# Stacks of q and k by way of DRAM: two transfers out and four back, in place of sixteen inside SBUF

**Trace summary.** The page is one execution under the profiler, slowest core; times in us unless marked ns, Lnnn a source line. Parts: engine busy times, 40 slices in busy tenths (PEclk is TensorE's granted clock), DMA queues, the critical chain, the costliest instruction groups (busy, mean ns, idle before and its releaser), DMA issues.

```text
span 2962.2 us, 85189 instructions
## 1 busy us (share of the span) xinstructions
PE 2847.3 (96%) x30272; PEld 2274.6 (77%) x30272; DVE 1979.7 (67%) x3601; ACT 2088.7 (71%) x3716; POOL 392.2 (13%) x492
## 2 busy tenths in 40 slices
PE   6999999999999999999999999999999999999998
PEld 5888777887778877788777887778777787777875
DVE  5667766777566775677756776567765677656774
ACT  4777766777667775677756777667775677757774
POOL 1101300113001130001200022001220012200000
PEclk9999999999999999999999999999999999999999
DMA  7432432324332243333432334422343223432321
GB/s 240 130 83 74 121 111 80 85 73 119 113 86 78 74 119 114 84 79 82 114 111 80 78 85 112 117 78 72 92 132 98 76 71 94 137 88 58 80 66 44
DMA packets 235501, 283.41 MB, mean 96 GB/s; under 512 B 38544, under 2 KB 133904, under 8 KB 234288
## 3 DMA queue, kind: packets, MB, share of 16 engines
q1 hardware_dynamic: 235056, 277.63, 33.8%
HBM read 120.19 MB, written 23.07 MB: 48 GB/s over the span
## 4 chain that ended last, share of the span: by engine, by line
PE 79%; issue 8%; ACT 5%; SPq 4%; POOL 2%; DVE 2%; DMA 1%; ACTq 0%; DVEq 0%; POOLq 0%
PE blockT L532 23%; PE side L498 16%; PE o_acc L548 15%; PE scores L573 15%; PE side L514 6%; SPq L357 3%; ACT probs L693 2%; PE side L509 1%; ACT probsT L658 1%; PE scores L514 1%; POOL hT_lo L943 1%; PE side L502 1%; ACT v_sb L650 1%; ACT raw L644 1%; DMA q_stack<-part_lo 0%
## 5 line engine op out<-in xcount | busy, mean ns | idle before, releaser
L851 DVE CUSTOM_DVE_ANT_0 scores<-scores,adj_sb 128x1024 f32<-128x1024 f32 x1024 | 1259.1, 1230 | 792.7 <-PE scores L573 779.7
L693 ACT ACTIVATE probs<-scores,neg_max 128x1024 f32<-128x1024 f32 x1024 | 1143.4, 1117 | 192.2 <-DVE neg_max L851 150.5
L532 PEld LDWEIGHTS blockT<-ident,probs 128*128 128x128 f32 x8192 | 978.8, 141 | 273.9 <-issue 61.8
L532 PE MATMUL blockT<-ident,probs 128*128 128x128 f32 x8192 | 1178.8, 274 | 7.4 <-ACT probsT L658 4.5
L658 ACT ACTIVATE probsT<-blockT 128x512 f32<-128x512 f32 x1280 | 762.6, 600 | 559.6 <-PE blockT L532 535.5
L573 PE MATMUL scores<-k_stack,q_stack 128*128 128x512 f32 x2048 | 728.5, 437 | 36.1 <-ACT probs L693 27.7
L498 PE MATMUL side<-hT_hi,w_part 128*128 128x512 f32 x1488 | 638.3, 434 | 5.0 <-DVE rT L753 3.6
L861 DVE COPY probsT<-blockT 128x512 f32<-128x512 f32 x768 | 526.5, 686 | 116.8 <-PE blockT L532 98.8
L548 PE MATMUL o_acc<-probsT,v_sb 128*32 128x128 f32 x16384 | 501.1, 274 | 0.2 <-ACT probsT L658 0.2
L548 PEld LDWEIGHTS o_acc<-probsT,v_sb 128*32 128x32 f32 x16384 | 432.3, 110 | 43.6 <-issue 43.0
L573 PEld LDWEIGHTS scores<-k_stack,q_stack 128*128 128x128 f32 x2048 | 335.8, 189 | 164.6 <-issue 71.8
(11 more groups left out here) (66 smaller groups left out, 859.3 us busy)
## 6 DMA issues: line engine op xcount, KB each, us to landing
xbuf<-in_x SPq DMA_DIRECT2D x128, 256.0 KB, 3.3
adj_sb<-in_adj SPq DMA_DIRECT2D x64, 512.0 KB, 4.5
k_stack<-part_hi SPq DMA_DIRECT2D x504, 64.0 KB, 2.0
k_stack<-part_lo SPq DMA_DIRECT2D x504, 64.0 KB, 2.0
q_stack<-part_hi SPq DMA_DIRECT2D x504, 64.0 KB, 2.0
q_stack<-part_lo SPq DMA_DIRECT2D x504, 64.0 KB, 2.0
out<-xbuf SPq DMA_DIRECT2D x64, 256.0 KB, 2.0
w_part<-wk_split SPq DMA_DIRECT2D x31, 512.0 KB, 5.0
```

The costliest lines, as they stand in the source:

```text
L532: last = nc.tensor.transpose(blockT[:, half_of, n * P:(n + 1) * P], probs[:, step % RING, mi * P:(mi + 1) * P], ident[:, :])
L693: nc.scalar.activation(probs[:, s % RING, :], scores[:, s % 2, :], ACT.Exp, bias=neg_max[:, g % 2, t * J + j:t * J + j + 1], scale=-1.0, a ...
L851: nc.vector.tensor_tensor_reduce(out=scores[:, s % 2, :], in0=scores[:, s % 2, :], in1=adj_sb[:, t, :], scale=-2.0, scalar=BIG, op0=ALU.ad ...
```

**Starting point.**

| what | before |
|---|---|
| median of three runs | 2963.72 us |
| profiled execution, its own time | 2964.05 us |
| its span | 2962.2 us |
| TensorE matmul (PE) busy | 2847.3 us, 96% |
| TensorE weight load (PEld) busy | 2274.6 us, 77% |
| ScalarE (ACT) busy | 2088.7 us, 71% |
| VectorE (DVE) busy | 1979.7 us, 67% |
| GpSimd (POOL) busy | 392.2 us, 13% |
| DMA, share of 16 engines of the main queue | 33.8% |
| mean granted TensorE clock | 0.996 |
| stack transfers from part_hi and part_lo | 4 x 504, 64.0 KB each, 2.0 us to landing |

**Task.**

```python
# x (8, 1024, 512), adj (8, 1024, 1024), weights (512, 512); 16 heads of 32 columns
h = jnp.maximum(_layernorm(x, axis=-1), 0.0)
# inside: _L0_gnn_ref(h, adj, adj, Wq, Wk, Wv, Wo)
q = split_heads(x @ Wq.T)          # x is h here
k = split_heads(x @ Wk.T)
v = split_heads(x @ Wv.T)
bias = (spatial_encoding + edge_encoding)[:, None]      # adj + adj
a = jnp.einsum('bhnd,bhmd->bhnm', q, k) * scale + bias  # scale = 512 ** -0.5
row_nonzero = jnp.any(a != 0, axis=-1, keepdims=True)
a = jnp.where(row_nonzero, a, -jnp.inf)
p = jax.nn.softmax(a, axis=-1)
p = jnp.where(jnp.isnan(p), 0.0, p)
o = jnp.einsum('bhnm,bhmd->bhnd', p, v)
# heads joined again, then
x = x + o @ Wo.T
```

**Modification.** Outside the head phase the two parts of a k or q unit are written whole to DRAM (`part_rows`, one place for each of k and q, half and part), and two ticks later each of the four quads is read back from there for all four heads at once. GpSimd now waits for the write to DRAM, and no longer for the spreading. The semaphores of the stacks are one for each half, and no longer one for each half and head, in the head phase as well, where the sixteen transfers stay.

```diff
+        part_rows = nc.dram_tensor("part_rows", (4, 2, P, D), F32, kind="Internal").ap()
...
-        k_stacked = [[sem(f"k_stacked{c}{j}") for j in range(J)] for c in range(2)]
-        q_stacked = [[sem(f"q_stacked{c}{j}") for j in range(J)] for c in range(2)]
+        parts_kept = sem("parts_kept")
+        k_stacked = [sem(f"k_stacked{c}") for c in range(2)]
+        q_stacked = [sem(f"q_stacked{c}") for c in range(2)]
...
+            def keep_parts(kind, c, done, count, stacks):
+
+                sp.wait_ge(done, count)
+                apart(sp, count)
+                wait_apart(sp, {"k": k_stacked, "q": q_stacked}[kind][c], stack_count(stacks))
+                for n in range(2):
+                    sp.dma_start(part_rows["kq".index(kind) * 2 + c, n], part[n].bitcast(F32)
+                                 ).then_inc(parts_kept, 16)
...
+            def rows_by_head(kind, c, n):
+                return part_rows["kq".index(kind) * 2 + c, n].rearrange("(j d) n -> d j n", j=J)
...
+            def stack_q(c, kept, used):
+
+                sp.wait_ge(parts_kept, kept * 32)
+                apart(sp, kept)
                 wait_apart(sp, qk_done, used)
-                for j in range(J):
-                    for quad, rows in enumerate((hi, hi, lo, lo)):
-                        sp.dma_start(q_stack[quad * HD:(quad + 1) * HD, j, c * D:(c + 1) * D].bitcast(F32),
-                                     rows[j * HD:(j + 1) * HD, :].bitcast(F32)).then_inc(q_stacked[c][j], 16)
+                for quad in range(4):
+                    sp.dma_start(q_stack[quad * HD:(quad + 1) * HD, :, c * D:(c + 1) * D].bitcast(F32),
+                                 rows_by_head("q", c, quad // 2)).then_inc(q_stacked[c], 16)
...
-                        if u[0] == "k":
-                            stack_k((gu + 1) % 2, u[1], raw_parted, part_index(b, gu, u) + 1)
...
+                        if u[0] in ("k", "q"):
+                            keep_parts(u[0], u[1], raw_parted, part_index(b, gu, u) + 1,
+                                       bf * G + gf)
...
+                    for gu, u in units_ending(tick - 3, first, last):
+                        if u[0] == "k":
+                            stack_k((gu + 1) % 2, u[1], kept_index(b, gu, u) + 1)
+                        if u[0] == "q" and (gu, u) != (G - 1, ("q", 1)):
+
+                            stack_q(u[1], kept_index(b, gu, u) + 1,
+                                    b * STEPS + gu * T * J + (T * J // 2 if u[1] == 0 else 0))
...
-                        if t == 0:
+                        if t == 0 and j == 0:
                             for c in range(2):
-                                wait(pe, k_stacked[c][j], (b * G + g + 1) * 16 * 4)
-                        if t % 4 == 0:
-                            wait(pe, q_stacked[t // 4][j], (b * G + g + 1) * 16 * 4)
+                                wait(pe, k_stacked[c], stack_count(b * G + g + 1))
+                        if t % 4 == 0 and j == 0:
+                            wait(pe, q_stacked[t // 4], stack_count(b * G + g + 1))
...
-                    if kind == "k":
-                        if c == 0:
-                            stacked(q_stacked[1], bf * G + gf)
-                        else:
-                            stacked(k_stacked[0], bf * G + gf + 1)
-                    else:
-                        stacked(k_stacked[1] if c == 0 else q_stacked[0], bf * G + gf + 1)
+                    wait(pool, parts_kept, 32 * kept_index(b, g, unit))
+                    apart(pool, b)
```

More of the change, by code:

```diff
@@ L113 @@
 HEAD_SPLITS = sum(u[0] in SPLIT for u in HEAD)
+KEPT = [gu for gu in SPLITS if gu[1][0] in ("k", "q")]
 END = [("o", t) for t in range(4)] + [("rT", 1), ("rB", 1)] + [("o", t) for t in range(4, T)]
@@ L256, in wait, with apart @@
                 eng.wait_ge(s, value)
+        def apart(eng, value):
+            if not isinstance(value, int):
+                eng.sem_inc(passed, 1)
         def wait_apart(eng, s, value):
             wait(eng, s, value)
-            if not isinstance(value, int):
-                eng.sem_inc(passed, 1)
+            apart(eng, value)
         def unit_index(b, first, last, g, unit):
@@ L278, in part_index, with stack_count, kept_index @@
             return split_index(b, g, unit) - HEAD_SPLITS
+        def stack_count(n):
+            return 16 * 16 + (n - 1) * 16 * 4
+        def kept_index(b, g, unit):
+            return b * len(KEPT) + KEPT.index((g, unit)) - 1
         def w_slot(g, n):
@@ L339, in load_w @@
                              ).then_inc(w_loaded[slot], 16)
-            def stack_k(buf, c, done, count, parts=part):
-                hi, lo = parts
-                wait_apart(sp, done, count)
-                for j in range(J):
-                    for quad, rows in enumerate((hi, lo, hi, lo)):
-                        sp.dma_start(k_stack[quad * HD:(quad + 1) * HD, buf, j, c * D:(c + 1) * D].bitcast(F32),
-                                     rows[j * HD:(j + 1) * HD, :].bitcast(F32)).then_inc(k_stacked[c][j], 16)
@@ L350, in stack_q @@
-            def stack_q(c, done, count, used, parts=part):
-                hi, lo = parts
-                wait_apart(sp, done, count)
+            def keep_parts(kind, c, done, count, stacks):
[5 more added lines that the diff above has]
+                                 ).then_inc(parts_kept, 16)
@@ new lines, in stack_first @@
+            def stack_first(kind, c, parts):
+                sp.wait_ge(side_retired, HEAD.index((kind, c)) + 1)
+                rows = {"k": k_stack[:, 0], "q": q_stack}[kind]
+                stacked = {"k": k_stacked, "q": q_stacked}[kind][c]
+                for j in range(J):
+                    for quad in range(4):
+                        of = parts[quad % 2 if kind == "k" else quad // 2]
+                        sp.dma_start(rows[quad * HD:(quad + 1) * HD, j, c * D:(c + 1) * D].bitcast(F32),
+                                     of[j * HD:(j + 1) * HD, :].bitcast(F32)).then_inc(stacked, 16)
@@ new lines, in rows_by_head, with stack_k @@
+            def rows_by_head(kind, c, n):
+                return part_rows["kq".index(kind) * 2 + c, n].rearrange("(j d) n -> d j n", j=J)
+            def stack_k(buf, c, kept):
+                sp.wait_ge(parts_kept, kept * 32)
+                apart(sp, kept)
+                for quad in range(4):
+                    sp.dma_start(k_stack[quad * HD:(quad + 1) * HD, buf, :, c * D:(c + 1) * D].bitcast(F32),
+                                 rows_by_head("k", c, quad % 2)).then_inc(k_stacked[c], 16)
@@ L384, in _ @@
             load_adj(0, 0)
-            stack_k(0, 0, side_retired, HEAD.index(("k", 0)) + 1)
-            stack_k(0, 1, side_retired, HEAD.index(("k", 1)) + 1, first_part["k", 1])
+            stack_first("k", 0, part)
+            stack_first("k", 1, first_part["k", 1])
             wait(sp, side_computed, HEAD.index(("q", 1)) + 1)
             wait(sp, w_kept["q"], 32)
-            stack_q(0, side_retired, HEAD.index(("q", 0)) + 1, 0, first_part["q", 0])
+            stack_first("q", 0, first_part["q", 0])
             load_adj(0, 1)
@@ L393, in _ @@
             load_w(1, "k")
-            stack_q(1, side_retired, HEAD.index(("q", 1)) + 1, 0)
+            stack_first("q", 1, part)
             keep_w("v")
@@ L433, in body @@
                             load_x(b + 1, u[1] + 4, False)
+                    for gu, u in units_ending(tick - 3, first, last):
[4 more added lines that the diff above has]
+                                    b * STEPS + gu * T * J + (T * J // 2 if u[1] == 0 else 0))
                     if g == G - 1 and group_tick == Q_STACK_TICK:
-                        stack_q(1, raw_parted, part_index(b, g, ("q", 1)) + 1, b * STEPS + g * T * J)
+                        stack_q(1, kept_index(b, g, ("q", 1)) + 1, b * STEPS + g * T * J)
                     if g == G - 1 and not last and group_tick % 8 == 7:
@@ L632, in retire_head @@
                     else:
-                        for j in range(J):
-                            wait(act, k_stacked[0][j], 16 * 4)
+                        act.wait_ge(k_stacked[0], stack_count(1))
                     nc.scalar.activation(hi, bank[:, :], ACT.Copy, scale=SCALE / 2).then_inc(hi_split, 1)
@@ L915, in find_rstd @@
                                         ALU.pow).then_inc(rstd_done, 1)
-            def stacked(parts, count):
-                for j in range(J):
-                    wait_apart(pool, parts[j], count * 16 * 4)
             def split(b, g, unit, index):
@@ L946, in _ @@
                 find_rstd(0, t)
+            pool.wait_ge(q_stacked[1], stack_count(1))
             def body(b, first, last):
```

**After the run.** The kernel now needs 0.59% more time.

The changed kernel takes 2983.87 us (median of five runs, 2982.88 to 2984.7) against 2964.5 us before (five runs, 2962.72 to 2967.95): a ratio of 1.0059, 95% interval 1.0044 to 1.0073. It is slower by 0.6%, some 19 us. The profiled spans are 2982.9 and 2962.2 us.

What follows compares the result with a forecast made beforehand. The prediction took TensorE, 96% busy, to bound the kernel, so only its idle time counted. Its terms summed as 2963.7 - 11 + 4, about 2957 us, range 2948 to 2965.

Steps and rivals of the forecast that it cites:

- the batch ends: Last group of each batch: GpSimd starts some 2.5 us earlier, saving 1.6 us of TensorE idle at seven ends, minus 11 us.
- the start: First tile: the first score waits for all heads of q, fourth step near 61 us, plus 4 us, once.
- a third, larger one: Between start and batch ends: fewer transfers, each stack landing a few us later, several ticks in hand; given nothing.
- the chain raw, split, raw: At batch ends, the part of TensorE's idle time expected to stay, leaving a gain of 1.6 us at each.
- the waits for k_stack: GpSimd's long waits, 199.6 us, go away but end while TensorE is busy with other work; given nothing.
- The slower side: Batch ends give back nothing, start costs its full 6.6 us, time 2970 us; slower by over 0.2% had chance 0.09.

**Why the prediction was wrong.**

- **The outcome.** The forecast was 2957 us, range 2948 to 2965, faster. It came out at 2983.87 us against 2964.5 us, slower by 0.6%. The sum had two terms, minus 11 us at the batch ends and plus 4 us at the start; both were mis-sized, and a third, larger one was put at nothing.
- **The main cause.** The loop over batches 1 to 6 has five jumps back. With the stack issued in four transfers in place of sixteen, SyncE issues most of the following loads of x, adj and weights 4 to 8 us ahead of the jump and no longer around it, and they are still queued on the DMA engines when the engines jump. TensorE's gap there was 1.7 to 3.2 us and became 4.6 to 4.8 us (23.6 us in all five, 11.4 us before), and the boundary (last step of a batch to the fifth of the next) grew from 19.3 to 22.2 us: 14.7 us over five jumps. Behind each of the five gaps the granted clock is at 0.50 for a while, before behind one of them; what this adds to the 14.7 us was not measured apart. The cause is shown from both sides: with these loads held until the jump, the changed kernel took 2964.41 us; with 2 MB of idle copies queued ahead of the jump, the kernel before took 2986.93 us; with the loop written out, the changed kernel took 2953.99 us and the kernel before 2950.57 us.
- **What the gap is.** The trace doesn't say for which engine a packet of an instruction queue is fetched, so that TensorE waits for its own instructions is an inference. It is a close one: at all thirty jumps of the six kernels with the loop, TensorE's first scores start 1.7 to 2.5 us behind the end of a 16 KB packet of the instruction queue q8. Before the change this packet started 1.0 to 1.3 us ahead of TensorE's stop, after it 1.6 to 1.8 us behind the stop, and with the loads held until the jump 1.2 us ahead again. The Trainium skill, "Runtime: NRT & Kernel Launch", section "Instruction fetch mechanics", says of a jump to code outside the sequencer's small window that it "forces a DMA fetch of the target page before execution can continue". By that rule the traces agree: there is no such gap at any boundary once the loop is written out, it was 1.5 to 1.9 us at the jumps with the DMA engines nearly idle, and up to 6.5 us behind the queued copies. Full DMA engines alone don't make it long: with one copy of 1 MB issued 2.0 us before TensorE's stop, at three jumps of the kernel before, they were busy to 0.92 to 1.03 and the gaps 1.6 to 2.9 us.
- **The step that failed.** The prediction said of everything between start and batch ends that the transfers are fewer, that each lands a few us later, and that the last of a group has several ticks in hand, and put nothing for it. Only the stacks' own deadline was looked at, and it holds: behind the start TensorE waits for no stack. The loads around it cost 14.7 us at the jumps. Not looked at was what else stands in SyncE's queue behind the stack and what its earlier start collides with. The profile before had the hint: at the first scores of these batches TensorE sat idle for 1.7 to 3.2 us, in two cases with no releaser named. The prediction doesn't weigh this gap.
- **The gain at the batch ends was mis-sized.** Put at 1.6 us for each of seven ends, 11 us in all, it measured 4.75 us over the six batches of the loop, 0.8 us each, and nothing in batch 0. Even these 4.75 us are not shown to be the split's: with the loop written out in both kernels the six batch ends took 470.8 us with the change and 471.2 us without it. The split of k does start without its wait of 3.09 us, but the wait of 1.51 us for normalised rows stayed as it was: the normalisation of a tile still stands between the splits of hT on GpSimd. Of the wait for raw ahead of it, 0.18 us of 0.78 us went at the end of the second batch. The part that was thought to stay with the chain raw, split, raw was the larger one.
- **The start was right in kind, and a third too small.** Waiting for all heads of q was put at 4 us, with the fourth step near 61 us. The fourth step came at 63.12 us in place of 57.08 us, 6.0 us later, as the third and the fourth follow one another at 2.6 us as before. At the end of batch 0 the delay was 4.85 us, since steps 4 to 100 won back 1.2 us there. That this end figure lies near the 4 us is luck.
- **Nothing was given for the waits for k_stack.** That holds as far as the traces show: 199.6 us of GpSimd's waiting vanished, and apart from 1.2 us in steps 4 to 100 of batch 0 no stretch became faster by more than 0.8 us a batch.
- **The slower side was named with the wrong cause.** The forecast's way to a slower kernel, 2970 us, rested on no gain at the batch ends and a dearer start. Both came in part, but with the loads held until the jump the changed kernel took 2964.41 us, and with the loop written out in both kernels the change cost 3.4 us: without the jumps it would not have been much slower.
- **Left open.** Steps 4 to 100 cost 0.7 us more in each of the six batches, in small shifts at the same steps each time; with the loop written out in both kernels this difference was gone (1611.0 us with the change, 1611.6 us without), so the whole-stack waits and the longer way of the stacks are not its cause by themselves. The last 32 matmuls took 1.7 us more, which is what a mean granted clock of 0.90 over those 17 us takes, where it was 1.00 before; why the clock fell there is open.

**What to carry to other kernels.**

Before a transfer queue is made faster, read what stands behind it in that queue, and where those transfers will then run. At the back edge of a loop look at the gap of each engine and at the busy share of the DMA engines around it; here large loads did better issued early enough to drain (2967.87 us with 1 MB of them moved earlier), or only at the jump (2964.41 us), than queued ahead of it (2983.87 us). A wait with no releaser that recurs once per turn of a loop is a sign to test with the loop written out, before anything is built around it.

**What the runs showed of the hardware that was not expected.**

A jump back costs TensorE 1.5 to 1.9 us of idle time even with the DMA engines nearly idle ahead of it (a share of 0.10 to 0.13 in the last 4 us), and up to 6.5 us with 2 MB of copies queued. The whole boundary cost 3.6 us more than one without a jump in the kernel before (19.3 against 15.7) and 6.5 us more in the changed one. Behind the gap of 4.8 us TensorE ran at a granted clock of 0.50 for some 4 us of its work, 1.22 us for two score matmuls in place of 0.72; behind the gap of 2.00 us of the kernel before it stayed at 1.00. The length of the gap alone doesn't decide it: the clock fell to 0.50 behind all ten gaps of 4.5 us or more (five with the change, five behind the two copies), but also behind one of 1.84 us with the loads held, while behind gaps of 2.7 and 2.8 us with the loads of x moved earlier it stayed at 1.00.
